# Another order of the steps of all five engines in a four-layer graph kernel

## The edit

Only the table ORDER changes. No step is added or dropped, every step does what it did, and the semaphore waits are the same. Of the lists, these parts are spoken of below.

```diff
     "sync": [
-        ("load_x", 0, 0), ("load_x", 0, 1), ("load_adj", 0, 0), ("fetch", 2), ("load_x", 0, 2), ("fetch", 0),
-        ("fetch", 1), ("fetch", 3), ("load_x", 0, 3), ("fetch", 8), ("fetch", 6), ("fetch", 4), ("fetch", 5),
...
-        ("load_x", 4, 3), ("load", 2), ("load", 3), ("store", 3, 2), ("store", 3, 0), ("load_x", 5, 0),
-        ("store", 3, 1), ("load_res", 4, 0), ("load_adj", 4, 0), ("load_res", 4, 2), ("load_res", 4, 1),
-        ("load_x", 5, 2), ("load_x", 5, 1), ("store", 3, 3), ("load_res", 4, 3), ("load_x", 5, 3), ("store", 4, 0),
...
+        ("load_x", 0, 0), ("load_x", 0, 1), ("load_adj", 0, 0), ("cols", 0), ("load_x", 0, 2), ("fetch", 0),
+        ("fetch", 1), ("fetch", 2), ("fetch", 4), ("fetch", 3), ("fetch", 5), ("fetch", 6), ("fetch", 7),
+        ("load_x", 0, 3), ("fetch", 8), ("fetch", 9), ("fetch", 10), ("fetch", 11), ("vectors", 0), ("bk", 0),
...
+        ("store", 2, 3), ("load_x", 4, 3), ("load", 2), ("load", 3), ("store", 3, 0), ("load_res", 4, 0),
+        ("load_adj", 4, 0), ("store", 3, 2), ("store", 3, 3), ("store", 3, 1), ("load_res", 4, 2), ("load_x", 5, 0),
+        ("load_x", 5, 2), ("load_res", 4, 1), ("load_x", 5, 1), ("load_x", 5, 3), ("load_res", 4, 3), ("store", 4, 0),
...
     "scalar": [
-        ("norm", 0, 0), ("split", 0, 0), ("norm", 0, 1), ("split", 0, 1), ("hyp", 0, 0), ("hyp", 0, 1), ("split", 0),
-        ("split", 1), ("split", 2), ("adj0", 0, 0), ("adj0", 0, 1), ("split", 3), ("split", 4), ("split", 5),
...
+        ("norm", 0, 0), ("split", 0, 0), ("norm", 0, 1), ("split", 0, 1), ("split", 0), ("hyp", 0, 0), ("hyp", 0, 1),
+        ("split", 1), ("adj0", 0, 0), ("adj0", 0, 1), ("split", 2), ("split", 3), ("split", 4), ("split", 5),
...
     "vector": [
-        ("sums", 4, 0), ("tr", 4, 0), ("tr", 4, 1), ("lin2", 3, 2), ("lin2", 3, 3), ("score", 4, 0), ("score", 4, 1),
-        ("score", 4, 2), ("score", 4, 3), ("tr", 4, 2), ("stats", 5, 0), ("tr", 4, 3), ("c11", 4, 0), ("c22", 4, 0),
-        ("sums", 4, 1), ("sj", 4, 0), ("c21", 4, 0), ("stats", 5, 1), ("alpha", 4, 0), ("stats", 5, 2), ("sj", 4, 1),
-        ("c11", 4, 1), ("c22", 4, 1), ("alpha", 4, 1), ("z6", 4, 0), ("stats", 5, 3), ("z7", 4, 0), ("tt", 4, 0),
...
+        ("score", 4, 2), ("tr", 4, 2), ("score", 4, 3), ("c11", 4, 0), ("c22", 4, 0), ("sums", 4, 1), ("sj", 4, 0),
+        ("tr", 4, 3), ("stats", 5, 0), ("stats", 5, 1), ("stats", 5, 2), ("stats", 5, 3), ("c11", 4, 1), ("c21", 4, 0),
+        ("alpha", 4, 0), ("sj", 4, 1), ("c22", 4, 1), ("alpha", 4, 1), ("z6", 4, 0), ("tt", 4, 0), ("tt", 4, 1),
...
     "gpsimd": [
-        ("resid", 1, 0), ("deg", 1, 0), ("deg", 1, 1), ("resid", 1, 1), ("resid", 1, 2), ("mid", 1, 0), ("mid", 1, 1),
-        ("split", 16), ("split", 17), ("split", 18), ("mid", 1, 2), ("resid", 1, 3), ("mid", 1, 3), ("stats", 2, 0),
...
+        ("deg", 1, 0), ("deg", 1, 1), ("resid", 1, 0), ("mid", 1, 0), ("mid", 1, 1), ("resid", 1, 1), ("mid", 1, 2),
+        ("split", 16), ("split", 17), ("resid", 1, 2), ("resid", 1, 3), ("mid", 1, 3), ("stats", 2, 0),
...
```

More of the change, by code:

```diff
@@ L61 @@
     "sync": [
-        ("load_x", 0, 0), ("load_x", 0, 1), ("load_adj", 0, 0), ("fetch", 2), ("load_x", 0, 2), ("fetch", 0),
-        ("fetch", 1), ("fetch", 3), ("load_x", 0, 3), ("fetch", 8), ("fetch", 6), ("fetch", 4), ("fetch", 5),
-        ("cols", 0), ("fetch", 7), ("fetch", 9), ("fetch", 10), ("fetch", 11), ("fetch", 12), ("fetch", 13),
-        ("fetch", 14), ("fetch", 15), ("vectors", 0), ("load_adj", 1, 0), ("load_x", 1, 0), ("load_x", 1, 1),
-        ("load_x", 1, 2), ("wv", 0), ("load_x", 1, 3), ("store", 0, 0), ("store", 0, 2), ("fetch", 16),
@@ L67 @@
[L67 to L71, removed]
@@ L72 @@
-        ("store", 2, 1), ("store", 2, 0), ("store", 2, 3), ("load_x", 4, 0), ("load_x", 4, 2), ("load_x", 4, 1),
-        ("load_x", 4, 3), ("load", 2), ("load", 3), ("store", 3, 2), ("store", 3, 0), ("load_x", 5, 0),
-        ("store", 3, 1), ("load_res", 4, 0), ("load_adj", 4, 0), ("load_res", 4, 2), ("load_res", 4, 1),
-        ("load_x", 5, 2), ("load_x", 5, 1), ("store", 3, 3), ("load_res", 4, 3), ("load_x", 5, 3), ("store", 4, 0),
-        ("load_x", 6, 0), ("store", 4, 1), ("load_adj", 5, 0), ("store", 4, 3), ("load_x", 6, 1), ("load_res", 5, 1),
@@ L77 @@
[L77 to L81, removed]
@@ new lines @@
+        ("fetch", 12), ("fetch", 13), ("fetch", 14), ("fetch", 15), ("load_adj", 1, 0), ("load_x", 1, 0),
+        ("load_x", 1, 1), ("wv", 0), ("load_x", 1, 2), ("load_x", 1, 3), ("fetch", 16), ("store", 0, 3),
+        ("store", 0, 2), ("store", 0, 0), ("store", 0, 1), ("fetch", 17), ("load_x", 2, 1), ("load_x", 2, 0),
+        ("fetch", 18), ("fetch", 21), ("fetch", 19), ("load_x", 2, 2), ("load_x", 2, 3), ("fetch", 20),
+        ("load_adj", 2, 0), ("fetch", 22), ("fetch", 23), ("store", 1, 0), ("fetch", 26), ("b1", 0), ("store", 1, 1),
@@ new lines @@
+        ("fetch", 27), ("fetch", 24), ("fetch", 25), ("store", 1, 3), ("load_x", 3, 1), ("load_x", 3, 0),
+        ("load_adj", 3, 0), ("store", 1, 2), ("load_x", 3, 2), ("load", 0), ("load_x", 3, 3), ("load", 1),
+        ("store", 2, 2), ("store", 2, 0), ("store", 2, 1), ("load_x", 4, 1), ("load_x", 4, 0), ("load_x", 4, 2),
+        ("store", 2, 3), ("load_x", 4, 3), ("load", 2), ("load", 3), ("store", 3, 0), ("load_res", 4, 0),
+        ("load_adj", 4, 0), ("store", 3, 2), ("store", 3, 3), ("store", 3, 1), ("load_res", 4, 2), ("load_x", 5, 0),
@@ new lines @@
+        ("load_x", 5, 2), ("load_res", 4, 1), ("load_x", 5, 1), ("load_x", 5, 3), ("load_res", 4, 3), ("store", 4, 0),
+        ("load_x", 6, 0), ("store", 4, 1), ("load_res", 5, 0), ("load_adj", 5, 0), ("store", 4, 3), ("store", 4, 2),
+        ("load_res", 5, 1), ("load_x", 6, 1), ("load", 4), ("load_x", 6, 3), ("load_x", 6, 2), ("load", 5),
+        ("load_adj", 6, 0), ("store", 5, 0), ("load_res", 5, 2), ("load_res", 5, 3), ("load_x", 7, 0), ("store", 5, 1),
+        ("load_rows", 6, 0), ("load_res", 6, 0), ("store", 5, 2), ("store", 5, 3), ("load_x", 7, 1), ("load_x", 7, 2),
@@ L84 @@
+        ("load_res", 6, 1), ("load_res", 6, 2), ("load_res", 6, 3), ("load_x", 7, 3), ("load_rows", 7, 0),
+        ("store", 6, 1), ("store", 6, 0), ("store", 6, 2), ("load_adj", 7, 0), ("store", 6, 3), ("load_res", 7, 3),
+        ("load_res", 7, 2), ("load_res", 7, 0), ("load_res", 7, 1), ("store", 7, 1), ("store", 7, 0), ("store", 7, 2),
+        ("store", 7, 3),
     ],
@@ L88 @@
         ("adj0", 0, 3), ("lin1", 0, 2), ("tra", 0, 0), ("lin1a", 0, 3), ("tra", 0, 1), ("vecsum", 0), ("lin1", 0, 3),
[L89 to L92, removed]
+        ("trb", 0, 0), ("lina", 0, 0), ("lina", 0, 1), ("const", 0), ("trb", 0, 1), ("linb", 0, 0), ("tra", 0, 2),
@@ L93 @@
+        ("linb", 0, 1), ("tra", 0, 3), ("lina", 0, 2), ("lina", 0, 3), ("hyp", 1, 0), ("trb", 0, 2), ("trb", 0, 3),
+        ("hyp", 1, 1), ("adjb", 0, 0), ("adjb", 0, 1), ("linb", 0, 2), ("linb", 0, 3), ("adj0", 1, 0), ("adj0", 1, 1),
+        ("hyp", 1, 2), ("adjb", 0, 2), ("adjb", 0, 3), ("hyp", 1, 3), ("lin1a", 1, 0), ("lin1", 1, 0), ("lin1a", 1, 1),
         ("adj0", 1, 2), ("adj0", 1, 3), ("lin1", 1, 1), ("lin1a", 1, 2), ("lin1", 1, 2), ("lin1a", 1, 3),
-        ("tra", 1, 0), ("tra", 1, 1), ("lin1", 1, 3), ("lina", 1, 0), ("tra", 1, 2), ("trb", 1, 0), ("trb", 1, 1),
@@ L95 @@
-        ("vecsum", 1), ("lina", 1, 1), ("vecsum", 2), ("linb", 1, 0), ("vecsum", 3), ("trb", 1, 2), ("lina", 1, 2),
-        ("tra", 1, 3), ("adjb", 1, 0), ("linb", 1, 1), ("lina", 1, 3), ("adjb", 1, 1), ("trb", 1, 3), ("linb", 1, 2),
+        ("tra", 1, 0), ("tra", 1, 1), ("lin1", 1, 3), ("lina", 1, 0), ("trb", 1, 0), ("vecsum", 1), ("tra", 1, 2),
+        ("lina", 1, 1), ("vecsum", 2), ("linb", 1, 0), ("vecsum", 3), ("trb", 1, 1), ("lina", 1, 2), ("trb", 1, 2),
+        ("tra", 1, 3), ("linb", 1, 1), ("lina", 1, 3), ("adjb", 1, 0), ("adjb", 1, 1), ("trb", 1, 3), ("linb", 1, 2),
@@ L122 @@
     "scalar": [
-        ("norm", 0, 0), ("split", 0, 0), ("norm", 0, 1), ("split", 0, 1), ("hyp", 0, 0), ("hyp", 0, 1), ("split", 0),
-        ("split", 1), ("split", 2), ("adj0", 0, 0), ("adj0", 0, 1), ("split", 3), ("split", 4), ("split", 5),
-        ("norm", 0, 2), ("split", 0, 2), ("split", 6), ("split", 7), ("deg", 0, 0), ("hyp", 0, 2), ("hyp", 0, 3),
-        ("split", 8), ("split", 9), ("adj0", 0, 2), ("split", 10), ("split", 11), ("norm", 0, 3), ("split", 0, 3),
-        ("split", 12), ("split", 13), ("split", 14), ("deg", 0, 1), ("split", 15), ("lin1", 0, 0), ("lin1", 0, 1),
@@ L128 @@
[L128 to L136, removed]
-        ("vecsplit", 3), ("lin1", 1, 3), ("trb", 1, 0), ("linb", 1, 0), ("seedb", 1, 3), ("midnorm", 1, 3),
@@ new lines @@
+        ("split", 1), ("adj0", 0, 0), ("adj0", 0, 1), ("split", 2), ("split", 3), ("split", 4), ("split", 5),
+        ("norm", 0, 2), ("split", 6), ("hyp", 0, 2), ("split", 7), ("split", 0, 2), ("split", 8), ("hyp", 0, 3),
```

(79 more changed lines are left out.)

85 lines of the change are left out of this document (25 added, 60 removed), and 95 rows, old and new, of the table ORDER.

## What the kernel has to compute

```python
def prop(v, H, w):            # hypergraph: H = (adj != 0), w = first row of adj
    m = Be[:, :, None] * einsum('nce,nch->neh', H, v)      # Be = 1 / H.sum(axis=1)
    return Dn[:, :, None] * einsum('nce,neh->nch', H, m)   # Dn = 1 / (H @ w)

# layer 0: hidden width 1024; h is relu(layernorm(x)), and the result adds h as well
t = layer_norm(relu(prop(h @ W1.T) + b1)) * gamma + beta
x = x + prop(t @ W2.T) + b2 + h
# layer 1: three graph convolutions of width 512, relu after the first two
x = x + adj @ (relu(adj @ (relu(adj @ (h @ W1) + b1) @ W2) + b2) @ W3) + b3
# layer 2: T = rows of adj * exp(leaky_relu(s_j + s_i)), normalised
x = x + relu(h @ Wk[0] + T @ h @ Wk[1] + T @ T @ h @ Wk[2] + biases)
# layer 3: mean over the neighbours, concatenated with h
x = x + relu(concat([h, adj @ h / max(deg, 1e-6)]) @ W.T)
```

## Baseline

| | |
|---|---|
| median of 3 runs | 366.15 us (365.4 to 368.33) |
| the profiled execution's own time | 364.83 us |
| its span, slowest core | 363.0 us (cores 352.3 to 363.0) |
| TensorE matmuls busy | 340.0 us, 94% |
| VectorE, ScalarE, GpSimd busy | 270.4, 204.8, 240.7 us |
| shares of the chain that ended last | PE 38%, POOL 21%, DVE 15%, DMA 11%, ACT 6%, issue 6% |
| granted TensorE clock, slowest core, mean | 0.969 |

### Profiler output for the unedited kernel

The page is one execution under the profiler, slowest core; times in us unless marked ns, Lnnn a source line. Parts: engine busy times, 40 slices in busy tenths (PEclk is TensorE's granted clock), DMA queues, the critical chain, the costliest instruction groups (busy, mean ns, idle before and its releaser), DMA issues.

```text
span 363.0 us, 5450 instructions; the slowest of 8 cores (352.3 to 363.0 us)
## 1 busy us (share of the span) xinstructions
PE 340.0 (94%) x1706; PEld 283.2 (78%) x1706; DVE 270.4 (74%) x570; ACT 204.8 (56%) x384; POOL 240.7 (66%) x348
## 2 busy tenths in 40 slices
...
DMA packets 25715, 38.39 MB, mean 106 GB/s; under 512 B 7763, under 2 KB 8787, under 8 KB 25558
## 3 DMA queue, kind: packets, MB, share of 16 engines
...
## 4 chain that ended last, share of the span: by engine, by line
PE 38%; POOL 21%; DVE 15%; DMA 11%; issue 6%; ACT 6%; SPq 2%; DVEq 0%; POOLq 0%; ACTq 0%
PE ps L778 11%; PE ps L779 10%; PE ps L780 10%; POOL w_lo L1751 7%; DMA raw<-wk 4%; DMA out<-x_res 3%; PE ps L835 2%; DMA x_in<-out 2%; DVE w_lo L1695 2%; PE ps L800 2%; POOL row_lo L1751 2%; POOL x_res L1829 2%; POOL rstd L1773 2%; ACT w_hi L1082 2%; POOL x_res L1831 1%
## 5 line engine op out<-in xcount | busy, mean ns | idle before, releaser
L778 PE MATMUL ps<-w_hi,col_hi 128*128 128x512 f32 (+1 forms) x288 | 116.0, 403 | 7.0 <-DVE col_lo L1351 3.0
L779 PE MATMUL ps<-w_lo,col_hi 128*128 128x512 f32 (+1 forms) x288 | 112.7, 391 | 0.0
L780 PE MATMUL ps<-w_hi,col_lo 128*128 128x512 f32 (+1 forms) x288 | 112.6, 391 | 0.0
L1751 POOL TENSOR_TENSOR w_lo<-raw,w_hi 128x512 fp32r<-128x512 f32 x40 | 53.5, 1353 | 28.2 <-ACT w_hi L1082 28.2
L778 PEld LDWEIGHTS ps<-w_hi,col_hi 128*128 128x128 f32 x288 | 55.6, 193 | 20.2 <-DVE col_lo L1351 3.5
L780 PEld LDWEIGHTS ps<-w_hi,col_lo 128*128 128x128 f32 x288 | 55.5, 193 | 11.7
L779 PEld LDWEIGHTS ps<-w_lo,col_hi 128*128 128x128 f32 x288 | 55.7, 193 | 10.1
L1082 ACT ACTIVATE col_hi<-ps 128x512 fp32r<-128x512 f32 x64 | 36.7, 579 | 30.3 <-PE ps L803 16.9
L778 PE MATMUL ps<-w_hi 128*128 128x512 f32 (+1 forms) x96 | 35.1, 365 | 1.2 <-DVE ps L1555 1.1
L780 PE MATMUL ps<-w_hi,w_lo 128*128 128x512 f32 (+1 forms) x96 | 34.0, 355 | 0.0
L779 PE MATMUL ps<-w_lo,w_hi 128*128 128x512 f32 (+1 forms) x96 | 34.0, 355 | 0.0
(11 more groups left out here) (189 smaller groups left out, 709.6 us busy)
## 6 DMA issues: line engine op xcount, KB each, us to landing
...
```

The costliest lines, as they stand in the source:

```text
L778: nc.tensor.matmul(out_ap, lhs_hi, rhs_hi, start=start, stop=False, **checks)
L779: nc.tensor.matmul(out_ap, lhs_hi, rhs_lo, start=False, stop=False, **checks)
L780: return nc.tensor.matmul(out_ap, lhs_lo, rhs_hi, start=False, stop=stop, **checks)
L1751: return Q.tensor_tensor(out_ap, full, f32(hi), ALU.subtract)
```

## Forecast, written ahead of the run

TensorE was taken to bound the kernel. From 366.15 us, 2.5 and 2.1 us came off and 1.0 and 0.6 us were given back: 363.15, say 363.2 us, range 357.5 to 369.5 us.

## On the chip

Faster: a run takes 3.1% less time than it did.

| | before | after |
|---|---|---|
| median | 366.07 us (365.4 to 368.33, 4 runs) | 353.85 us (353.31 to 353.94, 4 runs) |
| ratio | | 0.969, 95% interval 0.965 to 0.973 |
| the profiled execution's own time | 364.83 us | 353.76 us |
| its span, slowest core | 363.0 us | 352.0 us |
| spans of the 8 cores, mean | 358.3 us (352.3 to 363.0) | 349.4 us (347.3 to 352.0) |

The kernel became 3.1% faster, 12.2 us. The same 5450 instructions run. The mean core gained 358.3 - 349.4 = 8.9 us; the rest of the slowest core's 11.0 us is that the cores now end closer together. In nearly all executions of the experiments, of the kernel before too, two or more cores ran at a granted clock of 0.88 to 0.93 and ended some 4% later, which hides differences of the slowest core, so those kernels are compared by the mean span of the cores over 0.95.

The account below looks back on a forecast made before the run.

Parts of the forecast that it names:

- TensorE bounds the kernel: Whole kernel: TensorE's matmuls cover 340.0 of the 363.0 us span; only 23.0 us idle and stalls hidden in busy time are winnable.
- The three largest waits: TensorE's waits: 4.6 us for the first incidence product, 2.8 us for the normalised hidden tile, 2.1 us for a Strassen corner.
- GpSimd's residual adds hold TensorE for 2.5 us near 102 us: Layer 0, second group: degrees and middle statistics run about 5 us sooner, ending a 2.8 us wait; 2.5 us taken off.
- The corner, 2.1 us: VectorE stands 2.51 us on an x tile before the fourth product's corner; corners ahead of that tile's statistics win 2.1 us.
- 1.0 us given back by the late x tile of layer 2: load_x 5,0 issues behind three more stores and residual loads, four statistics precede the second pair's corner: 1.0 us lost.
- 0.6 us elsewhere: Reshuffling in the rest of the kernel was put at 0.6 us lost.
- The start neither wins nor loses much: Start: the 4.6 us wait hangs on the adjacency load and stays; ScalarE splits weight block 0 before the first hyp copies.
- The strongest rival: In-order queues block on late weight block 0 and layer 2 x tiles: about 370.5 us; slower by over 1% given 0.20.

## Looking back

### Why the prediction was wrong

Forecast were 363.2 us, in a range of 357.5 to 369.5 us; it was 353.85 us, below the range. The direction was right, the size a quarter of what came (3.0 of 12.2 us).

The main cause of the outcome is a lead that the new order of VectorE's steps makes in layer 0, 6.9 us of TensorE's time between 30 and 61 us, and that the new order of the transfers keeps to the end. Three runs show it, by the mean span of the cores, which was 358.8 and 358.5 us for the kernel before in two rounds and 349.4 us for the kernel after. With VectorE's list alone new, and only up to about 59 us, TensorE won 6.4 us in the same stretch; but VectorE first waited 4.5 us for a transfer of columns that the old list issues 14th and the new one fourth, and the kernel took 357.4 us. With all lists new up to the end of layer 0 the cores were ahead by 6.9 us there, and the kernel took 356.5 us. With everything new but the order of the transfers behind layer 0 the lead of 6.7 us was gone by 291 us, and the kernel took 357.1 us.

- **TensorE bounds the kernel, and only its idle time and hidden stalls can be won.** Right. Its idle time was named as 23.0 us, but the hidden part had no number. On the slowest core it was 1.57 us behind one wait and 1.45 us behind another, matmuls 0.43 us apart and not 0.23 us, at 1.2 GHz.
- **The three largest waits are 4.6, 2.8 and 2.1 us.** Misread. The list has 3.0 us for a low part that VectorE makes as its second largest, of which 2.82 us stand ahead of the first product with the second half of the hidden rows (linb 0,0). The sum had no term for it, and this is the largest term that it lacked. Those 2.82 us went whole, and with them the slow matmuls behind. On the slowest core the sum is 1.36 (first wait, 2.47 to 1.11) + 2.82 + 1.57 + 1.45 = 7.2 us, and the lead there rose from 0.1 to 7.3 us. Core 0 kept its clock through the same two waits before; it won 4.1 us of lead there where the others won 7.2 to 7.5, about the two waits and no more.
- **GpSimd's residual adds hold TensorE for 2.5 us near 102 us, and the degrees and statistics moved ahead win them.** This step failed. The 2.5 us wait for ScalarE's normalised tile that the list of waits shows is at 37.0 to 39.5 us, in the first group of layer 0; at 104.7 us stand 0.31 us. The list of waits gives no times, and the chain's row at 102 us fitted it by name only. Through that place the lead of the slowest core went from 7.8 to 8.3 us, those 0.3 us and little more. The wait in the first group shrank with VectorE's list alone new (1.11 us), so what was credited to GpSimd's list was won by VectorE's; that the sum went the right way is in part luck.
- **The corner, 2.1 us.** Right in mechanism, for the slowest core: the wait went whole, and the lead grew by 4.0 us there, since the clock had fallen behind this wait too (matmuls 0.43 us apart). But only that core had it in this size; the mean lead grew by 0.5 us there. A profile of the slowest core shows its own bad luck among what all cores share.
- **1.0 us given back by the late x tile of layer 2, 0.6 us elsewhere.** The first did not come, though the tile's issue stands behind two more stores, two residual loads and an adjacency load: the lead was 7.1 us at the fourth product of the first pair and 7.2 us at that of the second. Of the second, 1.8 us were given back at one place that the prediction did not name, where layer 1 starts and its bias arrives late (the lead fell from 7.0 to 5.2 us), and more than that was won behind it. On the whole the transfers went the other way: VectorE's idle time on them behind 130 us fell from 8.2 to 1.7 us. With the old transfers behind layer 0 it was 10.4 us.
- **The start neither wins nor loses much.** Right, 0.9 us lost by 30 us.

The strongest rival had in-order queues that block on a late transfer and give the wins back. That mechanism exists: it took the lead away when all but the transfers behind layer 0 was new, and the same waits stood, 10.0 us of them, when only layer 0 was new. The change had mostly put it right.

Why VectorE was late for linb 0,0 is shown in the trace. Moving one step of GpSimd in the old order, so that its residual adds start behind VectorE's three weight splits and not beside them, let three weight splits take 2.07 us in place of 5.21 us, and the 2.82 us wait went. That kernel's time was only 0.6 us (error 0.6) better, as later waits of TensorE took the lead back. In the changed kernel two of the three start ahead of the adds, and the low part stands ahead of the last split. That idling lets the clock fall is shown too: with one unused matmul put into each of the two waits of the old order, TensorE stood 1.6 us in the first and not 2.5, and the clock fell behind it on none of six cores, where it had fallen on five of them.

Not tried apart is which of the moved transfers of layers 1 to 3 matter how much. Two were read: the wk blocks ahead of the last x tile of their group, and, in layer 2, the last x tile of the next layer no longer behind a residual load. Before, VectorE waited 3.0 us for that tile on core 4, and TensorE then 2.1 us, until 289.6 us; seven of the eight cores had this wait of TensorE, from 0.35 to 2.1 us, and after the change none.
